# Pair scores at the head of every turn, another start-up order and other turns for the double lookups, in an attention and table-lookup FFN kernel

**Profiler page.** The page is one execution under the profiler, slowest core; times in us unless marked ns, Lnnn a source line. Parts: engine busy times, 40 slices in busy tenths (PEclk is TensorE's granted clock), DMA queues, the critical chain, the costliest instruction groups (busy, mean ns, idle before and its releaser), DMA issues.

```text
span 305.6 us, 6155 instructions; the slowest of 8 cores (299.2 to 305.6 us)
## 1 busy us (share of the span) xinstructions
PE 277.6 (91%) x2452; PEld 144.1 (47%) x2452; DVE 197.6 (65%) x333; ACT 149.3 (49%) x221; POOL 75.7 (25%) x112
## 2 busy tenths in 40 slices
PE   8598858889889999899899998989999999999996
PEld 3254324323243533323333333233688944888855
DVE  6378786898868786986989865880166480344401
ACT  1145443566549557888788788857411102111100
POOL 7375020240333203737124611124024000000000
PEclk9899967999999999999999999999999999999999
DMA  5734974654357755589948486421121101000001
GB/s 135 209 101 141 350 195 110 197 185 160 120 169 221 213 198 191 161 235 325 306 123 245 175 256 230 155 74 52 38 74 44 61 0 36 34 2 1 2 30 40
DMA packets 23132, 42.75 MB, mean 140 GB/s; under 512 B 4716, under 2 KB 6964, under 8 KB 23104
## 3 DMA queue, kind: packets, MB, share of 16 engines
q1 hardware_dynamic: 16420, 27.75, 28.9%
q0 software_dynamic: 5024, 13.69, 15.1%
q10 hardware_dynamic: 1660, 0.93, 1.0%
HBM read 16.84 MB, written 2.51 MB: 63 GB/s over the span
## 4 chain that ended last, share of the span: by engine, by line
PE 60%; DVE 13%; issue 10%; ACT 4%; DMA 4%; SPq 1%; POOL 1%; ACTq 1%; DVEq 0%; POOLq 0%
PE ps_j L1161 11%; PE ps_u L1318 9%; PE ps_d L1335 8%; PE ps_g L1318 8%; PE ps_o L1229 6%; PE ps_s L1169 5%; DVE mx L895 5%; PE ps_t L1169 4%; DVE onehot L906 4%; PE ps_s L1146 3%; DMA spread<-words 2%; ACT probs L751 2%; PE ps_s L1141 2%; ACT w L758 1%; DMA qs<-mt 1%
## 5 line engine op out<-in xcount | busy, mean ns | idle before, releaser
L895 DVE TENSOR_REDUCE mx<-ps_s 128x2 f32<-128x1024 f32 x64 | 76.8, 1221 | 16.7 <-PE ps_s L1169 16.6
L751 ACT ACTIVATE probs<-ps_t 128x1024 f32<-128x1024 f32 x64 | 65.5, 1024 | 35.1 <-PE ps_t L1169 34.1
L1161 PE MATMUL ps_j<-onehot,diag 128*32 128x512 fp8e4 (+1 forms) x1056 | 69.1, 382 | 4.4 <-ACT w L758 2.2
L906 DVE TENSOR_SCALAR onehot<-spread,bits 128x1024 uint32<-128x1024 uint32 (+1 forms) x66 | 48.2, 767 | 7.9 <-DMA spread<-words 7.7
L758 ACT ACTIVATE w<-ps_j 128x512 f16<-128x512 f32 (+1 forms) x66 | 39.1, 592 | 16.1 <-PE ps_j L1161 14.0
L1161 PEld LDWEIGHTS ps_j<-onehot,diag 128*32 128x32 f16 x1056 | 22.3, 96 | 42.1 <-ACT w L758 15.9
L568 POOL DMA_DIRECT2D idx_sb<-idx x33 | 21.4, 648 | 78.2 <-ACT words L425 78.1
L1169 PE MATMUL ps_t<-qs,ks 64*128 64x512 f32 x128 | 30.4, 470 | 5.9 <-DMA qs<-mt 3.5
L800 ACT ACTIVATE sil<-ps_g,scales 128x256 f32<-128x256 f32 (+1 forms) x22 | 10.5, 476 | 49.2 <-PE ps_g L1318 46.1
L1229 PE MATMUL ps_o<-probs,vt 128*17 128x512 f32 x256 | 34.1, 608 | 0.0
L1318 PE MATMUL ps_u<-xt,w 128*128 128x256 f16 (+1 forms) x264 | 32.4, 273 | 0.9 <-DVE hf L1105 0.9
(11 more groups left out here) (139 smaller groups left out, 230.3 us busy)
## 6 DMA issues: line engine op xcount, KB each, us to landing
spread<-words SPq DMA_DIRECT2D x64, 256.0 KB, 4.5
idx_sb<-idx POOLq DMA_DIRECT2D x32, 256.0 KB, 4.4
qs<-qp SPq DMA_DIRECT2D x12, 128.0 KB, 4.0
ks<-kp SPq DMA_DIRECT2D x12, 128.0 KB, 3.3
xn<-x SPq DMA_DIRECT2D x2, 512.0 KB, 5.6
cm<-ctx SPq DMA_DIRECT2D x2, 512.0 KB, 7.7
num<-o_sb SPq DMA_DIRECT2D x32, 32.0 KB
rows<-x POOLq DMA_DIRECT2D x4, 256.0 KB, 3.8
```

The lines of the kernel that those rows point to most:

```text
L751: act.activation(probs[:, g % 2, 2 * pp:2 * pp + 2, :], ps_t[:], ACT.Exp, scale=0.25).then_inc(exp_done, 1)
L895: dve.tensor_reduce(mx[:, s % 2, col:16:8], place_of(("step", b, n)), X, ALU.max).then_inc(ring_out, 1)
L906: ins = dve.tensor_scalar(onehot[:, k % 2, t, :, 0:n], half, (3, 1)[t], bits16[:].bitcast(U32), (ALU.logical_shift_left, ALU.logical_shift ...
L1161: ins = pe.matmul(ps_j[Q * g:Q * g + Q, 0:wide], diag[:, part, e, :], ones[:, e // 2:2 * wide:2], start=e == 0, stop=e == LQ - 1)
```

**Starting point.**

- median of 3 runs: 306.91 us
- the profiled execution: 307.45 us; span of its slowest core 305.6 us
- busy: TensorE, VectorE, ScalarE, GpSimd: 277.6, 197.6, 149.3, 75.7 us
- 0 to 20 us: TensorE busy, granted clock: 15.15 us, 0.91
- 20 to 35 us: 13.87 us, 1.00
- 35 to 45 us: 5.07 us, 0.76
- 45 to 60 us: 13.37 us, 0.82 (VectorE busy 11.49 us)
- 60 to 185 us, four stretches together: 116.70 us of 125, 1.00 (VectorE busy 103.09 us)
- 185 to 215 us: 26.58 us of 30, 1.00 (VectorE busy 15.54 us)
- 215 to 306 us (end of the turns, FFN): 86.88 us, 1.00

**Task.**

```python
def _L0_xattn_ref(target, source, target_mask, source_mask, Wq, bq, Wk, bk, Wv, bv):   # B=16, 256 channels, 512 columns
    q = jnp.einsum('oc,bct->bot', Wq, target) + bq[None, :, None]
    k = jnp.einsum('oc,bcs->bos', Wk, source) + bk[None, :, None]
    v = jnp.einsum('oc,bcs->bos', Wv, source) + bv[None, :, None]
    # 16 heads of 16 channels
    dot = jnp.einsum('bhdt,bhds->bhts', q, k) / math.sqrt(HEAD_DIM)
    mask = target_mask[:, :, :, None] * source_mask[:, :, None, :]
    dot = mask * dot - (1.0 - mask) * NEG
    amap = jax.nn.softmax(dot, axis=-1) * mask
    out = jnp.einsum('bhts,bhds->bhdt', amap, v)
...
def _ghost_linear(x, idx, lut):
    w = lut[idx]                      # a table of 16 values, 3 index matrices of 1376 x 512
    return jnp.einsum('bsh,oh->bso', x, w)
...
x = x + _L0_xattn_ref(_layernorm(x), ctx, mask, mask, ...)
h = _layernorm(x)
x = x + _ghost_linear(silu(_ghost_linear(h, gate_idx)) * _ghost_linear(h, up_idx), down_idx)
```

**Patch.** In every turn the score pair now stands first; behind it come the first ring entry of the turn, the first lookup, the second entry, `values`, the second lookup and further entries. Before, only the first six turns had the pair ahead of the steps. The five turns with two lookups are 53, 55, 57, 59 and 61 instead of 46, 50, 54, 58 and 60, and the second lookup of such a turn goes to bank 3 of `ps_s`, which the ring has left by then, so it waits for the copy of the last lookup of its own bank only. In the start-up, the turning of the mask moves ahead of the first steps, VectorE's `mask_high` and `table_scale` move behind `normalise` and behind the cuts, the first store of maxima goes to ScalarE's queue instead of SyncE's, and of the filler matmuls on zeros 3 (not 4) stand before the steps and 5 new ones behind the last entry of the start-up, ahead of the wait for the first maxima.

```diff
--- before.py
+++ after.py
@@ -52,7 +52,7 @@
 KPART = (1, 0, 0)
 SEL2, SEL1, MSEL = 8, 528, 1056
 SEL_AT = {"q": (SEL2, SEL1 - 4), "k": (SEL2 - 2, SEL1)}
-WARM, KEEP = 26, 4
+WARM, KEEP = 26, (3, 5)
 EXTRA = 3
 MASKS = 4
 QMASK = (0, 0, 1, 1)
@@ -75,20 +75,19 @@
 
 
 FIRST_STEPS = ((8,), (9,), (10,), (11, 12), (13, 14), (15,), (16,), (17,), (18, 19), (20,), (21,), (22,), (23, 24))
-EARLY = 6
 V_LATE = 3
 NEXT_JOBS = {9: "q", 11: "k", 13: "v", 19: "v", 23: "q", 25: "k"}
 MAX_TURNS = ((6, 13, 20, 28), (4, 12, 20))
 
-TWICE = (46, 50, 54, 58, 60)
+TWICE = (53, 55, 57, 59, 61)
 LOOK_TURN = sorted(TWICE + tuple(range(2, 63)))
 
 
 def first_entries():
 
     steps = [("step", 0, n) for n in range(QTURNS)]
-    return ([("q", 0, 0), ("k", 0, 0), ("qs", 0, 0), ("ks", 0, 0)] + steps
-            + [("ks", 0, 1), ("max", 0, 0), ("qs", 0, 1), ("mask", 0, 0)])
+    return ([("q", 0, 0), ("k", 0, 0), ("qs", 0, 0), ("ks", 0, 0), ("mask", 0, 0)] + steps
+            + [("ks", 0, 1), ("max", 0, 0), ("qs", 0, 1)])
 
 
 def entries_of(b, m):
@@ -117,6 +116,11 @@
 PLACE = {e: i for i, e in enumerate(RING)}
 BY_ACT = [e for e in RING if e[0] in ("ks", "qs")]
 BY_DVE = [e for e in RING if e[0] not in ("ks", "qs")]
+
+
+def second_of_turn(n):
+
+    return n > 0 and LOOK_TURN[n] == LOOK_TURN[n - 1]
 
 
 def looks_at(b, m):
@@ -372,6 +376,10 @@
         at = 2 * (PLACE[e] % RINGS)
         return ps_s[:, at:at + 2, :] if e[0] in ("step", "ks", "qs") else ps_s[:, at, :]
 
+    def look_place(n):
+
+        return ps_s[:, 3, :] if second_of_turn(n) else ps_j[:]
+
     def filled(eng, e):
 
         if e in HELD:
@@ -494,7 +502,6 @@
                 spread_words(sp, j)
             sp.wait_ge(hold_done, len(HELD))
             load_rows(1)
-            max_rows(sp, 0)
             stack(0, 2, 0)
 
             def load_group(n):
@@ -755,7 +762,7 @@
                     for n in looks_at(b, m):
                         act.wait_ge(look_done, n + 1)
                         k, part = n // 2, n % 2
-                        act.activation(w[:, part, k * GROUP:k * GROUP + group_width(k)], ps_j[:, 0:group_width(k)],
+                        act.activation(w[:, part, k * GROUP:k * GROUP + group_width(k)], look_place(n)[:, 0:group_width(k)],
                                        ACT.Copy).then_inc(look_out, 1)
                     if not last and m - 1 in NEXT_JOBS and NEXT_JOBS[m - 1] in "qk":
                         which = "qk".index(NEXT_JOBS[m - 1])
@@ -777,6 +784,7 @@
                 make_words(act, k)
             make_diagonals()
             take_stack(("ks", 0, 1))
+            max_rows(act, 0)
             raise_part(("q", 0, 1))
             take_stack(("qs", 0, 1))
             act.wait_ge(blank_out, 16)
@@ -990,29 +998,29 @@
             table_pick()
             table_weights()
             norm_stats(0)
+            normalise(0)
             mask_high()
-            normalise(0)
-            mask_low()
             dve.wait_ge(bias_in, 16)
             take_rows(0, 0, 0, "q")
-            table_scale()
+            mask_low()
             cut_high(("q", 0, 0), 0)
             take_rows(0, 0, 0, "k")
             cut_low(dve, ("q", 0, 0), 0)
             cut_high(("k", 0, 0), 1)
             cut_low(dve, ("k", 0, 0), 1)
+            table_scale()
             table_picked()
             take_rows(0, 0, 1, "k")
             table_parts()
             table_diagonals()
+            full(("mask", 0, 0))
+            dve.tensor_copy(mcol[:].rearrange("p b j -> p (b j)"), place_of(("mask", 0, 0))[:, 0:B * 4]
+                            ).then_inc(ring_out, 1)
             for n in range(QTURNS):
                 maxima(0, n)
             take_max(0, 0)
             take_v(0, 0, 0)
             take_rows(0, 0, 1, "q")
-            full(("mask", 0, 0))
-            dve.tensor_copy(mcol[:].rearrange("p b j -> p (b j)"), place_of(("mask", 0, 0))[:, 0:B * 4]
-                            ).then_inc(ring_out, 1)
             for cuts, name in enumerate("kq"):
                 cut_high((name, 0, 1), 2 + cuts)
                 cut_low(dve, (name, 0, 1), 2 + cuts)
@@ -1150,7 +1158,9 @@
 
                 k, part = n // 2, n % 2
                 wide = group_width(k)
-                wait(pe, look_out, n)
+                wait(pe, look_out, max([i + 1 for i in range(n) if second_of_turn(i) == second_of_turn(n)], default=0))
+                if second_of_turn(n):
+                    pe.wait_ge(ring_out, len(BY_DVE))
                 if n == 0:
                     drained(pe, ("v", 0, 0))
                     pe.wait_ge(diag_rdy, 1)
@@ -1158,7 +1168,7 @@
                 for e in range(LQ):
                     for g in range(4):
                         ones = onehot[:, k % 2, e % 2, g, 0:wide // 2].bitcast(F8)
-                        ins = pe.matmul(ps_j[Q * g:Q * g + Q, 0:wide], diag[:, part, e, :],
+                        ins = pe.matmul(look_place(n)[Q * g:Q * g + Q, 0:wide], diag[:, part, e, :],
                                         ones[:, e // 2:2 * wide:2], start=e == 0, stop=e == LQ - 1)
                 ins.then_inc(look_done, 1)
 
@@ -1242,8 +1252,8 @@
                 fill(e)
                 if e == ("k", 0, 0):
                     project(*HELD[0]).then_inc(hold_done, 1)
-                if e == ("ks", 0, 0):
-                    keep_warm(KEEP)
+                if e == ("mask", 0, 0):
+                    keep_warm(KEEP[0])
                 if e[0] == "step" and e[2] in (1, 2, 3, 4):
                     ins = project(*HELD[1], pieces=(e[2] - 1,))
                     if e[2] == 4:
@@ -1252,6 +1262,7 @@
                     ins = project(*HELD[2], pieces=(2 * e[2] - 9,))
                     if e[2] == 6:
                         ins.then_inc(hold_done, 1)
+            keep_warm(KEEP[1])
             pe.wait_ge(hold_out, len(HELD))
 
             def turn_rows(n, par):
@@ -1272,11 +1283,12 @@
                     s, j = g // 4, g % 4
                     half, g2 = s // 2, s % 2
                     made = entries_of(b, m)
-                    early = b == 0 and m < EARLY
+                    early = True
+                    looks = looks_at(b, m)
+                    if not early:
+                        for e in made[:1]:
+                            fill(e)
                     if m % QTURNS == 0:
-                        if not early:
-                            for e in made:
-                                fill(e)
                         if g > 0:
                             values(b, par, g - 1)
                         elif b > 0:
@@ -1284,21 +1296,21 @@
                         if b * 4 + s == 0:
                             pe.wait_ge(max0_in, 32)
                         wait(pe, max_in, (b * 4 + s) * 32)
-                    if m % QTURNS > 0 and not early:
-                        for e in made:
-                            fill(e)
                     wait(pe, exp_done, b * TURNS + m)
                     pair_scores(ps_t, ks, qs, half, 2 * g2 + pp, j * P).then_inc(t_done, 1)
                     if early:
-                        for e in made:
+                        for e in made[:1]:
                             fill(e)
-                    looks = looks_at(b, m)
                     for n in looks[:1]:
                         look_up(n)
+                    for e in made[1:2]:
+                        fill(e)
                     if pp == 0 and j > 0:
                         values(b, par, g - 1)
                     for n in looks[1:]:
                         look_up(n)
+                    for e in made[2:]:
+                        fill(e)
                     if m == 26 and last:
                         pe.wait_ge(ring_out, len(BY_DVE))
                         turn_rows(0, 0)
```

**Predicted.** TensorE was taken to bound the turns, busy 116.7 of the 125 us from 60 to 185 us. The terms, 1.2 + 3.1 - 1.8 = 2.5 us gained, gave a forecast of 304.4 us, range 300.8 to 308.2 us.

**After the run.** The edit saved 1.4% of the run time.

The kernel after takes 303.19 us (median of 4 runs, 302.64 to 303.98) against 306.95 us (306.48 to 307.58): ratio 0.9858, 95% interval 0.9828 to 0.9887, so 1.4% faster; the two medians by themselves are 3.8 us, 1.2%, apart. The profiled execution took 303.98 us, with a span of 302.2 us on its slowest core. The prediction was 304.4 us.

A forecast was written before the change was run, and what follows sets the result against it.

The forecast's parts named there:

- TensorE bounds the turns, so the gain is its idle time: Turns, 60 to 185 us: TensorE is busy 116.7 of 125 us, so moving instructions wins little more than its idle time.
- Half of the waits for VectorE and the copies gone, 3.1 us: Turns: of TensorE's waits, 4.4 us for VectorE and 1.9 us for ScalarE's copy, half goes, 3.1 us.
- Clock held by five fillers, 1.2 us counted at less than even odds: Start of the turns: fillers cover about 1.3 us idle; if the clock holds, at most 3.5 us gained, 1.2 us counted.
- The reordered start worth nothing much, as the store of the maxima waits for a stacking on ScalarE: Start-up: the reordered head gains nothing much, since the store of maxima still starts after the stacking ahead of it on ScalarE.
- 1.8 us given back by a late exponent and a late spreading DMA: Turns: the pair loses a 0.43 us cushion against the exponent, denser lookups in 53 to 61 squeeze the DMA; 1.8 us lost.

**Why the prediction was right, and where it was wrong.**

**The main cause.** The kernel became faster chiefly because a lookup now stands between the ring entries of a turn. Entries are the pieces of work that TensorE writes into the ring of two PSUM slots: steps, maxima and projections. A turn with three entries fills both slots and then waits for VectorE, at 1.22 us for a step's maxima, and a turn with two can wait for the slots of the turn before; the 16 matmuls of a lookup, 0.98 us at full clock, need no slot of the ring. With the entries put back together behind the score pair, the kernel took 306.56 us, ratio 0.9951 (0.9912 to 0.9989) to the kernel before. With them split and only the first entry put back ahead of the pair, it took 303.30 us, 0.9814 (0.9747 to 0.9882). The change itself has 0.9858 (0.9828 to 0.9887). In the first 32 turns the split is worth 3.6 us, with either order of pair and first entry. TensorE's waits for maxima from 40 to 140 us were 5.3 to 6.6 us on the eight cores with the whole old turn order, 4.0 to 4.6 us with only the split taken away, and 1.0 to 1.1 us with the split. The pair at the head of the turn, the most visible part of the change, is worth about 0.6 us there. Another 0.4 us of the 5.2 us by which these turns became shorter is no gain: the stretch ends at the first exponent of turn 32, and the step of that turn stands behind this point in the new order and ahead of it in the old.

**TensorE bounds the turns, so the gain is its idle time: right, but for the clock.** The waits for maxima between 40 and 140 us went from 5.9 to 1.0 us (medians of the cores), and the first 32 turns from 96.5 to 91.3 us. Waiting has a second price: with the entries together behind the pair, all eight cores fell to half clock behind the wait of 1.97 us ahead of the v projection of turn 13, which cost about 1.5 us more.

**Half of the waits for VectorE and the copies gone, 3.1 us: right in mechanism, too small in size.** It named the lookup ahead of the second entry, but counted the waits from 60 us on only, 4.4 us for maxima. Turns 3 and 4, which hold three and two entries, lie before, with a further wait of 0.90 us ahead of the first v projection, and 1.2 us ahead of the second step of turn 8 was left out (waits of TensorE in the kernel before, 60 to 210 us):

```profile
PE ps_s L1169 <- DVE mx L895: 1.2, 1, 1.2
```

More than half went, by the medians of the cores: of 5.9 us for maxima from 40 to 140 us 4.8, and of 1.9 us for the copies from 60 to 210 us 1.6, while the wait for the normalised columns `xn` grew from 0.6 to 1.5 us. The term should have read 3.6 us for the split alone.

**Clock held by five fillers, 1.2 us counted at less than even odds: wrong.** TensorE still idled 4.03 us behind them on the slowest core, the first pair took 0.80 us and the first lookup 1.90 us, as before. Without the fillers the kernel took 303.5 us, ratio 0.9885 (0.9846 to 0.9924), not distinguishable. The forecast also read the clock's return from a lookup of 0.98 us some 14 us behind the first pair, which is too late: in the kernel before, the v projection 11.1 us behind that pair already takes the 2.05 us that it has at full clock. The granted clock from 35 to 45 us was 0.61 to 0.71 on the eight cores, a mean over the two levels of 1.2 and 2.4 GHz; at the lower one a lookup takes 1.90 us, at the upper one 1.05 us. The Trainium skill, "TensorE: Matmul & The Clock Gate", Part 1, says that the gate passes either half or all of the pulses, according to how busy TensorE has been recently. The trace agrees: idle for the maxima, and then waiting for each exponent in the first turns, the engine comes out at the lower level with or without the fillers, and each lookup there costs 0.85 us more.

**The reordered start worth nothing much, as the store of the maxima waits for a stacking on ScalarE: wrong, above all on the cores whose mask comes late.** The store did not wait for the stacking: on all eight cores of the kernel after it was issued 0.03 us after VectorE wrote the turned maxima `mt`. What moved was the other end: before, VectorE sat 4.06 us in front of the mask's DMA with the normalisation behind it in its queue. With the normalisation first, the first q projection starts at 9.2 instead of 11.5 us (medians of the cores) and at 9.9 us at the latest instead of 12.9. The wait, in the timeline of VectorE of the kernel before:

```profile
10.87 0.55 DVE L981 TENSOR_SCALAR num<-num,mshift 128x512 f32<-128x512 f32 x1 [4.06 <-DMA num<-mask]
```

The three cores with the latest projection, 12.0 to 12.9 us, also had a granted clock of 0.91 from 0 to 20 us, where the other five had 1.00, and they were the three slowest. In the kernel after all eight have 1.00. With only that order undone the kernel took 303.97 us instead of 303.19, ratio 0.9917 (0.9884 to 0.9950), an interval that just meets that of the kernel after, and its slowest core was the one whose mask came latest, with a projection at 13.6 us. 0.9 us of the 2.3 us went again ahead of turn 0. There the store of the maxima is issued 1.7 us earlier (at 30.8 instead of 32.5 us), but 6.0 us pass from its issue to the first pair instead of 5.0. Whether this is the busier DMA or the store's move to ScalarE's queue wasn't tried.

**1.8 us given back by a late exponent and a late spreading DMA: half wrong.** The exponent was no cause: TensorE's wait for it from 60 to 210 us was 0.3 us after and 0.2 us before on the slowest cores, 0.2 and 0.5 us as medians. The DMA was, and more widely than forecast. Not only the dense turns 53 to 61 wait for one-hot columns (1.99 us at turn 57 on the slowest core) but turns 34 and 38 too, whose lookups did not move: 1.52 and 2.34 us on that core. Nothing of the DMA was changed there, and with the double lookups put back into their old turns these waits stayed. The turns ahead had become faster, which is the likely reason; the place of these DMAs was varied in no run. The two longest, 2.34 and 1.99 us, are each followed by a stretch at half clock, in which a lookup takes 1.76 to 1.90 us. With the entries together behind the pair, turns 32 to 63 took 74.0 us; with the split they took 75.3 us, and 76.3 and 76.9 us in two more kernels with the same turns. So part of what the split earns is paid back there. It is paid unevenly: the spans now spread over 9.4 us (292.8 to 302.2) instead of 6.4, and the metric is the slowest. The slowest core is 5.6 us over the middle one; 2.7 us of that lie in turns 32 to 63, 2.2 us ahead of turn 0, 0.8 us in between. That is why the middle core of the profiled execution gained 6.3 us and the slowest 3.4.

**The sum.** Forecast was 2.5 us, measured 3.8. That the two lie so near is partly luck, as two misses nearly cancel: the start, counted as nothing, brought about 1.4 us up to turn 0 in the profiled execution (2.3 less 0.9, medians of the cores), though only 0.4 to 0.9 us in the profiled executions of four other kernels with the same start-up; and the clock, counted as 1.2 us, brought nothing that could be measured. The rest is the split, larger than counted, less what the DMA took back.

**The double lookups and the second bank** stay open as a part of the gain. With both undone the kernel took 303.11 us in 3 runs, ratio 0.9896 (0.9822 to 0.9969). From turn 52 to the FFN it then took 28.2 us, nearly the same on all cores, where the change has 27.0 to 30.3; turns 32 to 51 were longer by 1.9 us. TensorE waited 1.2 us more for exponents and 0.4 us more for ScalarE's copies. The two parts were undone together, so neither has a price of its own.

**What to carry to other kernels.**

When a ring of few slots is filled by an in-order engine and drained by another, put work that needs no slot between two fills, and look at the groups of fills inside one turn, not at the average load. In a start-up, list for each engine what it waits for in queue order: a wait for a small late DMA holds everything behind it, related or not. When turns get faster, check each prefetch that is set in turns: its distance in microseconds has shrunk, and a new wait that lets the clock fall costs its own length and the slow work behind it (here 0.85 us on a lookup and 0.78 us on `values`).

**What the runs showed of the hardware that was not expected.**

- The clock fell in the middle of the turns, where TensorE had been busy: behind a single idle time of 2.34 us a lookup took 1.90 us and `values` 1.81 us. On another core of the same kernel an idle time of 2.63 us was followed by a lookup of 1.05 us, at full clock. The length of the one idle time does not decide it. The same wait of 1.97 us ahead of the v projection of turn 13 was followed by half clock on 2 of 8 cores of the kernel before, on 1 of 8 with the turn order alone put back, and on 8 of 8 with the entries together behind the pair.
- The mask's two small loads (8 KB each), issued among the first, were in at 7.9 us on one core and at 10.9 us on another of the same execution of the kernel before, and at 11.3 us on a core of a later run, where VectorE waited 4.50 us for them.
